# Context turns as transposes, four products at other steps, and the softmax reciprocals on GpSimd

## Chip, cores, metric

The kernel runs on one core of a Trainium2 chip. The metric is the device time of one execution in microseconds.

## What is computed

One transformer layer over 8 batches of 512 positions with 128 features: attention with 16 heads of 8, a layer norm, a mixture of 16 experts (8 chosen per position) with a shared net, and a second layer norm.

```python
x = L0_attn_embeddings                       # (8, 512, 128)
x = _layernorm(x + _L0_attn_ref(x, w_qkv))   # 16 heads of 8
x = _layernorm(x + _L0_ffn_ref(x, ...))      # 16 experts, 8 used, and a shared net
# in _L0_attn_ref
scores = jnp.einsum('bnqd,bnkd->bnqk', q, k) / jnp.sqrt(jnp.float32(h))
probs = jax.nn.softmax(scores, axis=-1)
ctx = jnp.einsum('bnqk,bnkd->bnqd', probs, v)
```

## The kernel before

All attention comes first, then all feed-forward. Attention takes batch after batch: the first one and the last one are written out, and the six between them are a hardware loop. A batch (a pass) has 4 units of 4 heads, and a unit has 16 steps (4 tiles of 128 positions times 4 heads), so a pass has 64 steps, numbered 0 to 63. The order of the work of each engine is written out by hand, and tables of step numbers at the top of the file say behind which step a rarer piece stands.

In step i, TensorE makes two score products. `score_q` (L1015) makes scores with queries on the partitions, for a unit two units ahead; VectorE takes the maximum of each row (`take_maximum`, L935). `score_k` (L1022) makes the transposed scores of the current unit, and ScalarE takes their exponentials (L889) into `probs`. The maxima of a unit are turned by TensorE (`turn_maxima`, L1059) behind the steps in `MAX_AFTER`, copied by ScalarE (`stage_shift`), split into a high and a low part by GpSimd (`split_shift`, L757 and L760), and written by two transfers of SyncE into rows of `q_aug` (L685), so that the next unit's exponentials come out shifted. TensorE waits for these transfers at the first step of that unit.

Score products for the maxima share four PSUM banks (`ps_bank` 0 to 2 and `ps_turned`) with the small products, in a ring: each use waits for the reader of the use four places before it (`bank_uses`, `wait_bank`). The exponentials' scores have three banks, `ps_k`. The small products are two projections of the next batch's queries and keys behind the steps in `QK_AFTER` (L1063), the projection of the values behind step 18 (L1071), the turns of the maxima and two turns of contexts.

`weigh_values` (L1035, four matrix products of two passes each) multiplies the exponentials of one tile with the values, behind the steps in `WEIGH_AFTER`. The values have a column of ones, so the sum of the exponentials comes along. The contexts of a pair of units stand transposed in `ps_sum`; ScalarE copies them (L849), TensorE turns them (`turn_context`, L338) behind steps 38 and 54 by a product with the identity, and ScalarE copies the result to `context_raw` (L349). VectorE takes the reciprocal of the sums two steps later (`invert_context`, L356), and GpSimd multiplies and adds the contexts to the residual stream (`add_context`, L365 and L373). The last pair is turned and added at the start of the feed-forward.

In the feed-forward each batch has 17 nets. TensorE makes the gate and up products (L1444, L1447), ScalarE the silu (L1328), GpSimd multiplies it with the routing weights (L1279), VectorE multiplies that with the up product (L1382), ScalarE and VectorE split the result into a high and a low part (L1308, L1369), and TensorE makes the down product (L1465 to L1468). GpSimd also takes the scale of the layer norm as a power of -0.5 (`take_scale`, L401).

## Time and profile before

| what | us |
|---|---|
| median of 3 runs | 678.55 (677.51 to 681.8) |
| profiled execution | 677.4 |
| its span, from its first to its last instruction | 675.7 |
| TensorE busy in the span | 655.9 |
| VectorE busy | 562.1 |
| ScalarE busy | 484.4 |
| GpSimd busy | 346.0 |

In the profile PE is TensorE, DVE VectorE, ACT ScalarE, POOL GpSimd and SP SyncE. Times of rows are counted from the span's start. L12 is line 12 of the kernel. The ends of matrix products are modelled, so neighbouring products overlap in the rows, and distances between starts are what can be trusted. An fp32 product appears as two instructions of one pass each.

### The profile page before, as it was taken

To read this page: it belongs to the slowest core of one execution; us is meant where nothing else is said; L and a number is where in the kernel's file an instruction comes from. 1 tells how busy PE (TensorE), PEld (TensorE's weight loads), DVE (VectorE), ACT (ScalarE), POOL (GpSimd) and SP (SyncE) were. 2 spreads that over 40 slices of the span, in tenths; PEclk is the share of its full clock that TensorE was granted. 3 is DMA by queue.
4 is the path that set the end of the run, shared out by engine and by line. 5 is a ranking of instruction groups with operands and counts; after the bars stand their busy time and mean duration, and the time that the engine had idled before them with its cause. 6 is when DMAs were issued, how large, how long until landed. Compare 5 with 4: busy or idle time off the path is not lost.

```text
span 675.7 us, 13837 instructions
## 1 busy us (share of the span) xinstructions
PE 655.9 (97%) x3704; PEld 386.0 (57%) x3704; DVE 562.1 (83%) x1145; ACT 484.4 (72%) x946; POOL 346.0 (51%) x418
## 2 busy tenths in 40 slices
PE   7899999999999999999999999999999999999995
PEld 3333343443434343434335888888788888888883
DVE  6979999999999999999954676868687786868675
ACT  2178888989989888889898656566655656565552
POOL 3043544526336263353442847666575757666563
PEclk9579999999999999999999999999999999999998
DMA  5345352522423233251104151240607051341601
GB/s 166 115 126 171 104 171 54 162 76 84 145 90 126 75 121 108 90 160 42 57 3 170 81 206 48 89 179 21 245 0 266 0 220 46 106 160 37 229 1 31
DMA packets 33500, 74.03 MB, mean 110 GB/s; under 512 B 3600, under 2 KB 13072, under 8 KB 29376
## 3 DMA queue, kind: packets, MB, share of 16 engines
q1 hardware_dynamic: 32384, 70.35, 30.4%
q0 software_dynamic: 1088, 3.34, 1.6%
q8 instruction: 13, 0.21, 0.1%
q14 instruction: 15, 0.12, 0.1%
HBM read 57.69 MB, written 15.47 MB: 108 GB/s over the span
## 4 chain that ended last, share of the span: by engine, by line
PE 74%; DVE 8%; ACT 6%; POOL 4%; issue 4%; DMA 2%; DVEq 0%; ACTq 0%; POOLq 0%; SPq 0%
PE ps_sum L1035 14%; PE ps_bank L1447 8%; PE ps_bank L1015 8%; DVE maxima L935 7%; PE ps_k L1447 5%; PE ps_turned L1015 5%; PE ps_bank L1444 4%; PE ps_k L1022 4%; PE ps_k L1468 4%; PE ps_k L1465 4%; PE ps_k L1466 4%; ACT probs L889 3%; POOL scaled L1279 3%; PE ps_bank L1063 3%; PE ps_k L1444 3%
## 5 line engine op out<-in xcount | busy, mean ns | idle before, releaser
L889 ACT ACTIVATE probs<-ps_k 128x512 f32<-128x512 f32 x500 | 266.5, 604 | 39.3 <-PE ps_k L1022 36.1
L935 DVE TENSOR_REDUCE maxima<-ps_bank 128x1 f32<-128x512 f32 x368 | 235.1, 683 | 10.5 <-PE ps_bank L1015 5.6
L1279 POOL TENSOR_TENSOR scaled<-silu,weights 128x512 f32<-128x512 f32 x128 | 165.5, 1294 | 105.1 <-ACT silu L1328 71.3
L1022 PE MATMUL ps_k<-q_aug,k_aug 32*128 32x512 f32 x500 | 159.5, 494 | 1.0 <-ACT probs L889 0.2
L1035 PE MATMUL ps_sum<-probs,v_ones 128*32 128x512 f32 x1024 | 136.6, 606 | 0.5 <-ACT probs L889 0.5
L1015 PE MATMUL ps_bank<-k_aug,q_aug 32*128 32x512 f32 x368 | 126.5, 498 | 4.5 <-DVE maxima L935 3.9
L1015 PEld LDWEIGHTS ps_bank<-k_aug,q_aug 32*128 32x128 f32 x368 | 51.3, 189 | 92.7 <-DVE maxima L935 73.7
L935 DVE TENSOR_REDUCE maxima<-ps_turned 128x1 f32<-128x512 f32 x144 | 98.4, 683 | 3.3 <-PE ps_turned L1015 2.7
L757 POOL TENSOR_TENSOR shift<-shift_raw,ones 16x128 fp32r<-16x128 f32 x31 | 13.8, 446 | 151.1 <-ACT shift_raw L854 151.1
L1022 PEld LDWEIGHTS ps_k<-q_aug,k_aug 32*128 32x128 f32 x500 | 68.3, 184 | 13.9 <-ACT probs L889 9.0
L1015 PE MATMUL ps_turned<-k_aug,q_aug 32*128 32x512 f32 x144 | 72.7, 505 | 2.4 <-DVE maxima L935 0.5
L1382 DVE TENSOR_TENSOR ps_bank<-scaled,ps_bank 128x512 f32<-128x512 f32 x64 | 44.3, 692 | 28.8 <-POOL scaled L1279 27.1
L1308 ACT CAST hidden_high<-ps_bank 128x512 fp32r<-128x512 f32 x72 | 42.3, 587 | 30.0 <-DVE ps_bank L1382 27.4
L1328 ACT ACTIVATE silu<-ps_bank 128x512 f32<-128x512 f32 x72 | 43.0, 597 | 24.7 <-POOL scaled L1279 13.7
L1328 ACT ACTIVATE silu<-ps_k 128x512 f32<-128x512 f32 x64 | 38.3, 598 | 23.1 <-PE ps_k L1447 21.1
L1015 PEld LDWEIGHTS ps_turned<-k_aug,q_aug 32*128 32x128 f32 x144 | 27.4, 190 | 47.3 <-DVE maxima L935 44.3
L1468 PE MATMUL ps_k<-hidden_low,nets_high 128*128 128x512 f32 x136 | 53.5, 393 | 0.2 <-DVE hidden_low L1369 0.2
L1465 PE MATMUL ps_k<-hidden_high,nets_low 128*128 128x512 f32 x136 | 53.6, 394 | 0.0
L1466 PE MATMUL ps_k<-hidden_high,nets_high 128*128 128x512 f32 x136 | 53.5, 393 | 0.0
L1369 DVE TENSOR_TENSOR hidden_low<-ps_bank,hidden_high 128x512 fp32r<-128x512 f32 x72 | 49.2, 684 | 0.0
L1382 DVE TENSOR_TENSOR ps_k<-scaled,ps_k 128x512 f32<-128x512 f32 x32 | 22.2, 693 | 22.0 <-POOL scaled L1279 20.5
L1035 PEld LDWEIGHTS ps_sum<-probs,v_ones 128*32 128x32 f32 x1024 | 20.2, 108 | 33.0 <-issue 25.5
(175 smaller groups left out, 1153.2 us busy)
## 6 DMA issues: line engine op xcount, KB each, us to landing
weights<-combine_rows SPq DMA_DIRECT2D x32, 1024.0 KB, 7.5
k_aug<-k_rows SPq DMA_DIRECT2D x31, 256.0 KB, 2.7
q_aug<-q_rows SPq DMA_DIRECT2D x31, 256.0 KB, 3.0
q_rows<-qk_high SPq DMA_DIRECT2D x16, 256.0 KB, 3.0
k_rows<-qk_high SPq DMA_DIRECT2D x16, 256.0 KB, 3.3
net_raw<-w_nets POOLq DMA_DIRECT2D x17, 192.0 KB, 3.3
xT_sb<-xT SPq DMA_DIRECT2D x8, 256.0 KB, 2.8
q_rows<-qk_low SPq DMA_DIRECT2D x8, 256.0 KB, 3.0
```

Source lines behind the costliest of these rows:

```text
L889: act.activation(probs[:, t, h, :], score_slot(i, last)[:], ACT.Exp, scale=ATT_SCALE).then_inc(exp_done, 1)
L935: dve.tensor_reduce(maxima[:, parity, TILES * h + t:TILES * h + t + 1], bank("q", (i - UNIT * AHEAD) % SCORES)[:], AX_X, ALU.max).then_inc ...
L1015: return pe.matmul(bank("q", (i - UNIT * AHEAD) % SCORES)[:], q_aug[rows, g, t * P:(t + 1) * P], k_aug[rows, g, :], start=True, stop=True) ...
L1022: return pe.matmul(score_slot(i, last)[:], k_aug[rows, g, t * P:(t + 1) * P], q_aug[rows, g, :], start=True, stop=True).then_inc(scores_k, 1)
L1035: last = pe.matmul(ps_ctx[32 * h:32 * (h + 1), :], v_ones[:, g, t, h, :], probs[:, t, h, :], start=opens, stop=closes)
L1279: pool.tensor_tensor(scaled[:, UP_BANK[s], :], silu[:, UP_BANK[s], :], r.weights[:, e, :], ALU.mult).then_inc(scaled_done, 1)
L1328: act.activation(silu[:, UP_BANK[s], :], ps_gate[s % 2][:], ACT.Silu).then_inc(silu_done, 1)
L1382: dve.tensor_tensor(ps_up[UP_BANK[n]][:], src, ps_up[UP_BANK[n]][:], ALU.mult).then_inc(hidden_done, 1)
L1447: return pe.matmul(dst[:], nets_high[:, s, j, :], x[half][:], start=False, stop=stop)
L1465: pe.matmul(ps_y[:], nets_low[:, n, 2, :], high, start=n == 0, stop=False)
L1466: pe.matmul(ps_y[:], nets_high[:, n, 2, :], high, start=False, stop=False)
L1468: pe.matmul(ps_y[:], nets_high[:, n, 2, :], low, start=False, stop=n == LAST).then_inc(down_done, 1)
```

## The change

Four things change. The context turns use TensorE's transpose in place of a product with the identity. Four step numbers change: the turn of the maxima behind step 6 goes to step 3, that behind step 33 to step 36, the first projection from step 5 to step 6, and the weighing of the third unit's last tile from step 51 to step 52. The reciprocal leaves VectorE: GpSimd takes a power of -1 of the 128x32 sums, in front of its multiplications, with a constant tile of -1 that it sets at the start. The helper `weighed_at` lists the tiles that are weighed behind a step.

```diff
-WEIGH_AFTER = [12, 15, 20, 23, 26, 29, 32, 35, 40, 43, 46, 51, 57, 60, 62, SCORES + 3]
-MAX_AFTER = [6, 20, 33, 54]
+WEIGH_AFTER = [12, 15, 20, 23, 26, 29, 32, 35, 40, 43, 46, 52, 57, 60, 62, SCORES + 3]
+def weighed_at(i):
+    return [divmod(n, TILES) for n, at in enumerate(WEIGH_AFTER) if at == i]
+MAX_AFTER = [3, 20, 36, 54]
-QK_AFTER = [5, 9]
+QK_AFTER = [6, 9]
...
 def turn_context(pe, c, ident, pair, odd, dst):
-        last = pe.matmul(dst[:, t * P:(t + 1) * P], c.context_T[:, odd, t * P:(t + 1) * P], ident[:],
-                         start=True, stop=True)
+        last = pe.transpose(dst[:, t * P:(t + 1) * P], c.context_T[:, odd, t * P:(t + 1) * P], ident[:])
...
-def invert_context(dve, c, pair, wait_ready):
-    dve.wait_ge(c.staged, pair + 1)
-    if wait_ready:
-        dve.wait_ge(c.ready, PAIR * pair)
-    dve.reciprocal(c.inverse[:], c.context_raw[:, :, :, HEAD]).then_inc(c.inverted, 1)
...
 def add_context(pool, c, stream, pair, b, second, wait_added=True):
+    pool.wait_ge(c.staged, pair + 1)
+    pool.tensor_tensor(c.inverse[:], c.context_raw[:, :, :, HEAD], c.minus_one[:], ALU.pow).then_inc(c.inverted, 1)
     pool.wait_ge(c.inverted, pair + 1)
...
+            pool.memset(c.minus_one[:], -1.0).then_inc(r.consts_set, 1)
...
-                        if at == CONTEXT_AFTER[0] + 2 and not first:
-                            invert_context(dve, c, 2 * b - 1, True)
-                        if at == CONTEXT_AFTER[1] + 2:
-                            invert_context(dve, c, 2 * b, not first)
...
-                        if i in WEIGH_AFTER:
-                            of, t = divmod(WEIGH_AFTER.index(i), TILES)
+                        for of, t in weighed_at(i):
...
-                    if s == 2 and first:
-                        invert_context(dve, c, 2 * BATCHES - 1, True)
```

TensorE in the loop body, steps 5 and 6 before: L1063 is the projection, L1015 and L1022 the two score products of step 6, L1059 the turn of the maxima; the other rows set registers for waits.

```order
L1047 REGISTER_ALU
L1105 ISA
L1063 MATMUL ps_bank<-xT_sb,w_sb 128x512
L1047 REGISTER_ALU
L1015 MATMUL ps_turned<-k_aug,q_aug 128x512
L1097 REGISTER_ALU
L1022 MATMUL ps_k<-q_aug,k_aug 128x512
L1047 REGISTER_ALU
L1058 ISA
L1059 MATMUL ps_bank<-ident,maxima 16x128
L1047 REGISTER_ALU
L1015 MATMUL ps_bank<-k_aug,q_aug 128x512
```

TensorE in the changed loop body, behind step 3 and in step 4 (lines are up to one lower there): L1034 is the weighing that closes the batch before, L1058 the turn of the maxima, L1014 and L1021 the score products.

```order
L1026 ISA
L1034 MATMUL ps_sum<-probs,v_ones 32x512 x4
L1046 REGISTER_ALU
L1057 ISA
L1058 MATMUL ps_bank<-ident,maxima 16x128
L1046 REGISTER_ALU
L1014 MATMUL ps_bank<-k_aug,q_aug 128x512
L1096 REGISTER_ALU
L1021 MATMUL ps_k<-q_aug,k_aug 128x512
L1046 REGISTER_ALU
L1014 MATMUL ps_bank<-k_aug,q_aug 128x512
L1096 REGISTER_ALU
```

The turn that followed a projection and one step now follows a weighing, and the projection comes one step later, with no turn behind it.

TensorE before, from step 33 to the weighing of step 35: the turn stands behind step 33.

```order
L1015 MATMUL ps_bank<-k_aug,q_aug 128x512
L1097 REGISTER_ALU
L1022 MATMUL ps_k<-q_aug,k_aug 128x512
L1047 REGISTER_ALU
L1058 ISA
L1059 MATMUL ps_turned<-ident,maxima 16x128
L1047 REGISTER_ALU
L1015 MATMUL ps_bank<-k_aug,q_aug 128x512
L1097 REGISTER_ALU
L1022 MATMUL ps_k<-q_aug,k_aug 128x512
```

TensorE in the changed program, from the weighing of step 35 to step 37: the turn stands behind step 36.

```order
L1034 MATMUL ps_sum<-probs,v_ones 32x512 x4
L1046 REGISTER_ALU
L1014 MATMUL ps_bank<-k_aug,q_aug 128x512
L1021 MATMUL ps_k<-q_aug,k_aug 128x512
L1046 REGISTER_ALU
L1057 ISA
L1058 MATMUL ps_bank<-ident,maxima 16x128
L1046 REGISTER_ALU
L1014 MATMUL ps_turned<-k_aug,q_aug 128x512
L1021 MATMUL ps_k<-q_aug,k_aug 128x512
```

The turn has moved past the weighing of step 35, so steps 33 to 35 stand without a gap.

GpSimd before, in the fourth unit of the loop body: L747 places values, L365 and L373 multiply and add the contexts, L780 and L782 split the weights of a net.

```order
L747 TENSOR_TENSOR v_ones<-v_stage,ones 128x16x8
L365 TENSOR_TENSOR context<-context_raw,inverse 128x4x32 x2
L370 REGISTER_ALU
L373 ISA
L373 TENSOR_TENSOR stream<-stream,context 128x4x64
L779 ISA
L780 ISA
L780 TENSOR_TENSOR nets_high<-net_raw,ones 128x384
```

GpSimd in the changed program, at the same place (lines are two higher).

```order
L749 TENSOR_TENSOR v_ones<-v_stage,ones 128x16x8
L362 TENSOR_TENSOR inverse<-context_raw,minus_ones 128x32
L367 TENSOR_TENSOR context<-context_raw,inverse 128x4x32 x2
L372 REGISTER_ALU
L375 ISA
L375 TENSOR_TENSOR stream<-stream,context 128x4x64
L781 ISA
L782 ISA
L782 TENSOR_TENSOR nets_high<-net_raw,ones 128x384
```

The power stands between the values' placing and the multiplications, and everything behind it in GpSimd's queue comes after it.

## Rows read from the trace of the kernel before

**Rows 1.** Busy time by stretch: start:end, length, busy us (instructions) per engine, clock, DMA.

```profile
158.40:199.60 41.20, 40.84 (x289) 16.50 (x288) 39.86 (x67) 36.98 (x77) 18.50 (x28) 1.00 0.35 107
...
24.00:44.00 20.00, 18.45 (x59) 7.11 (x63) 16.55 (x28) 8.87 (x17) 5.64 (x6) 0.54 0.26 79
...
405.00:443.00 38.00, 37.95 (x176) 30.70 (x175) 29.48 (x76) 23.09 (x44) 24.93 (x23) 1.00 0.27 102
```

**Rows 2.** Timeline of DVE, steps 4 to 11: start us, us, instruction [idle before].

```profile
161.01 1.29 DVE L935 TENSOR_REDUCE maxima<-ps_bank 128x1 f32<-128x512 f32 x2
162.50 0.69 DVE L935 TENSOR_REDUCE maxima<-ps_turned 128x1 f32<-128x512 f32 x1 [0.20 <-PE ps_turned L1015]
...
165.34 1.29 DVE L935 TENSOR_REDUCE maxima<-ps_bank 128x1 f32<-128x512 f32 x2 [0.30 <-PE ps_bank L1015]
```

**Rows 3.** Timeline of PE, the weighing behind step 3 to step 7.

```profile
159.49 1.06 PE L1035 MATMUL ps_sum<-probs,v_ones 128*32 128x512 f32 x8
160.48 0.49 PE L1015 MATMUL ps_bank<-k_aug,q_aug 32*128 32x512 f32 x1
...
160.92 1.12 PE L1063 MATMUL ps_bank<-xT_sb,w_sb 128*128 128x512 f32 x2
161.98 0.49 PE L1015 MATMUL ps_turned<-k_aug,q_aug 32*128 32x512 f32 x1
...
162.41 0.28 PE L1059 MATMUL ps_bank<-ident,maxima 128*16 128x128 f32 x1
162.62 0.50 PE L1015 MATMUL ps_bank<-k_aug,q_aug 32*128 32x512 f32 x1
```

**Rows 4.** Timelines of PE, ACT and DVE, steps 33 to 41.

```profile
179.77 0.28 PE L1059 MATMUL ps_turned<-ident,maxima 128*16 128x128 f32 x1
...
180.43 1.06 PE L1035 MATMUL ps_sum<-probs,v_ones 128*32 128x512 f32 x8
...
184.72 0.50 PE L1015 MATMUL ps_bank<-k_aug,q_aug 32*128 32x512 f32 x1
...
182.12 1.58 ACT L889 ACTIVATE probs<-ps_k 128x512 f32<-128x512 f32 x3
...
184.95 0.35 DVE L356 RECIPROCAL inverse<-context_raw 128x32 f32<-128x32 f32 x1
185.26 0.69 DVE L935 TENSOR_REDUCE maxima<-ps_bank 128x1 f32<-128x512 f32 x1
```

**Rows 5.** Timelines of PE and DVE, steps 51 to 57.

```profile
190.46 1.07 PE L1035 MATMUL ps_sum<-probs,v_ones 128*32 128x512 f32 x8
...
193.93 0.50 PE L1015 MATMUL ps_turned<-k_aug,q_aug 32*128 32x512 f32 x1
...
191.27 2.01 DVE L935 TENSOR_REDUCE maxima<-ps_bank 128x1 f32<-128x512 f32 x3
...
195.07 0.34 DVE L356 RECIPROCAL inverse<-context_raw 128x32 f32<-128x32 f32 x1
```

**Rows 6.** Groups by line and form, whole span: count, busy us, mean ns, idle before.

```profile
L338 PE MATMUL ps_bank<-ident,context_T 128*128 128x128 f32 x120 | 17.4, 288 | 0.0
...
L1474 PE MATMUL ps_turned<-ident,yT 128*128 128x128 f32 x32 | 4.8, 274 | 0.7 <-ACT yT L1301 0.7
...
L398 POOL TENSOR_TENSOR shifted<-moments,epsilon 128x4 f32<-128x4 f32 x16 | 3.2, 201 | 6.2 <-DVE moments L386 6.2
```

**Rows 7.** Chain that ended last, last pass: start us, us, what.

```profile
356.55 1.09 PE ps_bank L338 x8
```

**Rows 8.** Line L401, the power: ns min/median/max, first and last start.

```profile
L401 POOL TENSOR_TENSOR scale<-shifted,minus_half x16: 1006/1020/1357, 345.8 to 670.7; 128x4 f32<-128x4 f32 x16
```

**Rows 9.** Timeline of POOL, the next pass's first shift split.

```profile
204.70 0.45 POOL L757 TENSOR_TENSOR shift<-shift_raw,ones 16x128 fp32r<-16x128 f32 x1 [4.09 <-ACT shift_raw L854]
```

**Rows 10.** Timelines of DVE and PE, feed-forward, the bank ps_sum.

```profile
378.54 0.68 DVE L1369 TENSOR_TENSOR hidden_low<-ps_sum,hidden_high 128x512 fp32r<-128x512 f32 x1
...
382.33 0.40 PE L1444 MATMUL ps_sum<-x1T_high,nets_low 128*128 128x512 f32 x1
```

More of the change, by code:

```diff
@@ L289, in __init__ @@
         self.context_T = ctx.enter_context(nc.sbuf_tensor("context_T", [P, PAIR, SEQ], F32))
+        self.context = ctx.enter_context(nc.sbuf_tensor("context", [P, TILES, PAIR, GROUP, HEAD], F32))
         self.inverse = ctx.enter_context(nc.sbuf_tensor("inverse", [P, TILES * GROUP, PAIR], F32))
-        self.context = ctx.enter_context(nc.sbuf_tensor("context", [P, TILES, PAIR, GROUP, HEAD], F32))
+        self.minus_one = ctx.enter_context(nc.sbuf_tensor("minus_ones", [P, TILES * GROUP, PAIR], F32))
         self.context_raw = ctx.enter_context(nc.sbuf_tensor("context_raw", [P, TILES * GROUP, PAIR, HEAD + 1], F32))
@@ L831, in gpsimd @@
             pool.memset(r.minus_one[:], -1.0).then_inc(r.consts_set, 1)
+            pool.memset(c.minus_one[:], -1.0).then_inc(r.consts_set, 1)
             pool.memset(r.epsilon[:], EPS).then_inc(r.consts_set, 1)
             pool.wait_ge(v_pads_set, 1 + GROUPS)
-            pool.wait_ge(r.consts_set, 4)
+            pool.wait_ge(r.consts_set, 5)
             pool.wait_ge(v_staged, 1)
```

## Prediction

> **What bounds the kernel now.** The page's shares are means over stages, so the first view that I used was the table by stretch. One pass of the attention loop takes 41.2 us: TensorE (PE) busy 40.84, VectorE (DVE) 39.86, ScalarE (ACT) 36.98, GpSimd (POOL) 18.50, at a granted clock of 1.00. The feed-forward stretch 405:443 has PE busy 37.95 of 38 [rows 1]. Three engines near 41 in one loop means a ring: PE writes scores into four banks, DVE takes their maximum and so frees the bank, and PE writes further scores for ACT's exponentials. PE runs in program order, so a block of other products makes DVE wait, and DVE's lateness comes back as a late bank.
>
> So I read the timeline of the loop step by step, DVE and PE side by side (64 steps a pass; step n has a score product for maximum n, one for exponential n, and what is put behind them). The reader should look at the idle bracket of DVE and at what PE did just before. Four rules come out. Maxima follow each other by 0.60 us: two take 1.29, the last alone 0.69 (the row at 161.01). A maximum starts 0.53 after its score product (161.98 to 162.50). A weighing of values needs 1.00 from its start to the next product (159.49 to 160.48), a projection 1.06 (160.92 to 161.98), a turn of maxima 0.21 (162.41 to 162.62), and each starts 0.43 behind the step's last product [rows 2, 3]. A score product waits for the maximum four bank uses earlier.
>
> 64 maxima at 0.60 are 38.4 us; the other 2.8 us of a pass are DVE's waits, those at 162.50 and 165.34 among them, and two reciprocals.
>
> **The change part by part.** Times are of the pass that starts at 158.4; "late" and "early" are against it.
>
> *Turn 6 to 3, projection 5 to 6.* The weighing behind step 3 starts at 159.49 and lets the next product go at 160.48. Now the turn (0.21) stands there: product 4 at 160.69, maximum 4 at 161.22 instead of 161.01, maxima 5 and 6 at 161.82 and 162.42. Product 6 needs only maximum 3 and goes at about 161.0, so the projection behind it starts at 161.46 and product 7 at 162.52; maximum 7 at 163.05 just meets DVE's pace. Maxima 8 and 9 come at 163.65 and 164.25, the second projection starts at 163.59, product 10 at 164.65, maximum 10 at 165.18 instead of 165.34 [rows 2]. **0.15 us early**, and it stays: behind step 10 nothing changes until 33.
>
> *Turn 33 to 36.* Now it stands at 179.77, between score 33 and score 34 [rows 4]. Without it the weighing of step 35 starts 0.43 earlier (180.00 for 180.43, before the 0.15). Maximum 36 then meets DVE's pace. What is late next is ACT: it runs the exponentials 36 to 38 back to back (three in 1.58) and step 40's product waits for number 37. With the weighing 0.58 earlier, ACT's copy of the contexts in front of number 36 starts 0.44 earlier, where exponential 35 lets it, and the turn's staging copy, 0.15, now stands between 36 and 37: number 37 at 182.31 instead of 182.60 (182.12 + 0.48), so the weighing of step 40 and product 41 move from 184.72 to 184.39, maximum 41 from 185.26 to 184.93. **0.33 early in all**, 0.18 of it from here.
>
> *Reciprocal behind maximum 40.* It takes 0.35 of DVE at 184.95 [rows 4]. But maximum 41 starts 0.53 behind its product at 184.72, that is at 185.25: it would have waited anyway. By itself this removal gives **0**.
>
> *Weighing 51 to 52.* The weighing at 190.46 is followed by step 52 at 191.46. Now scores 52 run first (their bank is free with maximum 48), the weighing starts near 190.63, product 53 at 191.62, maximum 53 at 192.16. Before it is the last of three that begin at 191.27 and take 2.01 together, so 193.28 - 0.68 = 192.60 [rows 5]. **0.44 early in all.**
>
> *Context turn of step 54, reciprocal behind 56.* The turn is four transposes instead of eight passes. Product 56 at 193.93 does not wait for it but for maximum 54, so nothing is gained on it there. The reciprocal at 195.07 delays maximum 57 [rows 5], but maximum 58 waits for its product, which stands behind a weighing: 193.93 + 0.43 + 1.00 is 195.37, and 0.53 more is 195.90; the reciprocal, overlapping a little, and one maximum behind 195.07 come to the same time. **0** again; the 0.44 stays.
>
> *Transposes.* L338 has 120 instructions for 15 turns: eight a turn, 17.4 us of PE in all, 1.16 a turn. Other transposes here are one instruction per 128 columns: L1474 has 32 for eight batches, 4.8 us in all, 0.60 a turn [rows 6]. That is 0.56 us of PE less a turn, somewhat less where ends overlap: I take 0.45. In the loop this falls where ACT or a bank decides (steps 38 and 54). It counts in the last pass, where the turn of 1.09 lies on the chain that ended last [rows 7], and partly in the turn at the feed-forward's start.
>
> *Power on POOL.* One power of 128x32 per pair of contexts, in front of POOL's two multiplications. The trace has a power of 128x4 at 1020 ns median [rows 8]; an addition of 128x4 takes 201 [rows 6]. Bounds for 32 columns: 1.0 us, if the excess of 0.82 is paid once, and 0.20 + 8 x 0.82 = 6.8, if it is paid per column. No row decides; the nearest one is the power itself, so I take a value near it, 1.3, and keep 6.8 for the range. Cover: POOL is idle 4.09 us before the next pass's shift split (204.70, [rows 9]), and the copy that it waits for comes 1.9 earlier now, from ACT. Queued behind the power are the context's addition, the split of the next net's weights, its DMA issue, and that shift split, for which SP's two transfers and then step 16 wait. At 1.3 us it costs 0. In the feed-forward, POOL scales the nets' activations behind it: the low half made from ps_sum at 378.54 is done at 379.22 and PE uses that bank at 382.33 [rows 10], 3.1 us of cover: 0 as well.
>
> The Trainium skill ("GPSIMD Engine Reference", section 3.1 "Elementwise — side-by-side cycle accounting") counts about 2.6 cycles per element at 1.2 GHz and advises VectorE for elementwise work. By it the 28 further columns cost 0.06 us (an estimate), the power 1.1, and the sum stays; 1020 against 201 ns shows that a power is not priced by that rule.
>
> *What else moves.* The maxima's turn for the fourth unit comes 1.5 us later (181.3 for 179.77), and with it ACT's copy, POOL's split and SP's two transfers into q. No wait of PE on them stands out; bounds 0 and 1.5 a pass, I take 0. One more constant is set on POOL at the start, while it waits for v: 0.
>
> **Sum.** Six loop passes at 0.44: 2.6. First pass: its first part runs at a granted clock of 0.54 [rows 1], where the early steps' moves may lose what they gain; steps 33 and 51: 0.2. Last pass: 0.15 at the start and 0.45 for the turn: 0.6. Feed-forward turn: 0.2. Together 3.6 us. The profiled execution took 677.4 (span 675.7 and 1.7 around it): 673.8. The median of the runs, 678.55, is 1.15 above it, so the forecast is 675.0. Its own range is 672 to 678.
>
> **Rivals.**
> 1. *The power is paid per column, 6.8 us.* For: a software pow has no reason to be cheap per column. Against: nothing in the trace. It decides from about 3.1 us in the feed-forward and 4.1 in the loop. At 6.8, POOL comes free at about 207.4 instead of 200.6 (204.70 - 4.09), and the shift split is 2.7 late; the slack of its transfers is not read off, so 0 to 2.7 a pass, half of it taken: 1.35 - 0.44 = 0.9 a pass, 5.5 over six. The feed-forward loses 6.8 - 3.1 = 3.7. Less the 0.8 of the first and last pass: +8.4 on 678.55, 687: slower.
> 2. *The moves give nothing.* For: ACT and PE have a loop of their own (product, exponential, product three later) close to 0.60 a step, and my gains of 0.1 to 0.2 are near the error of such a replay. Against: the DVE waits at 162.50 and 165.34 are real idle time. 678.5.
> 3. *The reciprocals count in full.* For: DVE is busy 39.86 of 41.2. Against: maxima 41 and 58, above. 15 times 0.31 (184.95 to 185.26): 4.6 more, 670.4.
> 4. *The clock falls in the turns.* Stretch 405:443 has transposes of y, x1 and combine weights in it at a granted clock of 1.00 [rows 1], that is 2.4 GHz: against. A turn at 1.2 GHz would take 0.6 more, 16 turns 9.6, less the 3.6 of the sum: 685. The Trainium skill ("TensorE: Matmul & The Clock Gate", "Part 4: PE-mode transpose") says that the full clock does not engage for transposes; by that rule this rival comes, and the row speaks against it.
>
> **How the numbers follow.** Forecast 0.48 (675.0), rival 1 0.30 (687), rival 2 0.12 (678.5), rival 3 0.08 (670.4), rival 4 0.02 (685). A measurement here tells about 1% from no change: below 671.8 or above 685.3. Faster by more: most of rival 3 and the edge of the forecast, 0.07. Slower by more: somewhat over half of rival 1, and rival 4: 0.20. Within 1%: 0.73. The range reaches from the edge of rival 3 to the middle of rival 1, 671.5 to 686.5, because the power's cost is open between 1.0 and 6.8.
>
> **What would show it.** Right: a pass of 40.7 to 40.8 us; the turn right behind the weighing of step 3; no idle bracket on maxima 7 and 36; maxima 41 and 58 still start 0.53 behind their products although no reciprocal stands before them; 64 transposes for 128 passes; a power below 3 us; POOL still idle before the pass's first shift split. Wrong: a power near 7 us, POOL without idle time there, PE waiting for q_aug's shift transfers at step 16, and a hole in PE near 382 in the feed-forward. A pass still at 41.2 would show the moves to be worthless; one below 40.5 that DVE's own time decides.

## The result, and the profile after

The changed kernel takes 693.4 us (median of six runs, 687.8 to 699.5); the kernel before, beside it, 678.7. The ratio is 1.018, 95% interval 1.015 to 1.022: slower than before, and above the prediction's whole range, which ended at 686.5. Runs of one kernel differ here by the granted clock that their records show (0.974 to 0.977 where only the start is at half clock, down to 0.950 where more of the run is), so further down the medians stand beside the median of the runs at 0.974 or more.

The profiled execution took 687.8 us, its span is 686.1 (before: 677.4 and 675.7). Where the 10.4 us between the spans come from is read off the starts of each pass's first exponential and the end of each feed-forward batch's last down product:

| stretch | before | after | change | forecast |
|---|---|---|---|---|
| to the first exponential | 31.6 | 31.3 | -0.3 | 0 |
| first pass | 44.4 | 45.5 | +1.1 | -0.2 |
| six loop passes | 247.0 | 247.0 | 0.0 | -2.6 |
| last pass | 41.15 | 40.6 | -0.6 | -0.6 |
| last exponential to the end of the first feed-forward batch | 43.7 | 52.1 | +8.4 | -0.2 |
| seven further batches | 259.0 | 260.8 | +1.8 | 0 |
| rest | 8.8 | 8.8 | 0.0 | 0 |

The first question is the power, whose cost at this size no row of before showed ([rows 8] had 128x4 at 1020 ns). One line's view of the kernel after:

```profile
L362 POOL TENSOR_TENSOR inverse<-context_raw,minus_ones x16: 5438/5448/5475, 72.5 to 374.5; 128x32 f32<-128x32 f32 x16
```

It is 5.45 us, not 1.3: sixteen of them are 87 us more for GpSimd. The busy time by stretch answers to [rows 1]; a loop pass, then four pieces of the feed-forward's start, then the stretch shown of before:

```profile
158.97:200.22 41.25, 40.47 (x280) 15.59 (x280) 39.42 (x65) 36.70 (x76) 29.34 (x31) 1.00 0.33 106
364.40:376.40 12.00, 10.74 (x53) 7.57 (x51) 4.88 (x11) 9.18 (x19) 9.30 (x12) 1.00 0.88 351
376.40:383.00 6.60, 3.06 (x15) 2.00 (x13) 0.13 (x1) 0.75 (x2) 6.44 (x6) 1.00 0.00 0
383.00:390.00 7.00, 5.28 (x17) 4.52 (x17) 3.80 (x7) 3.77 (x8) 4.72 (x4) 0.51 0.00 0
390.00:400.00 10.00, 10.00 (x45) 8.15 (x44) 8.02 (x29) 5.12 (x9) 5.78 (x5) 1.00 0.00 1
405.00:443.00 38.00, 37.87 (x174) 30.40 (x173) 28.50 (x73) 23.05 (x43) 24.60 (x24) 1.00 0.27 109
```

In the third row POOL is the only engine that is busy throughout, with 6.44 of 6.60 us; PE has 3.06, all of it before 379.52, and DVE 0.13. In the fourth the granted clock is 0.51, that is 1.2 GHz for 2.4. What stands there, from the timelines of POOL, DVE, ACT and PE (answering to [rows 10]):

```profile
373.25 1.29 POOL L1277 TENSOR_TENSOR scaled<-silu,weights 128x512 f32<-128x512 f32 x1
374.50 5.45 POOL L362 TENSOR_TENSOR inverse<-context_raw,minus_ones 128x32 f32<-128x32 f32 x1
...
381.57 2.48 POOL L1277 TENSOR_TENSOR scaled<-silu,weights 128x512 f32<-128x512 f32 x2
...
382.87 0.69 DVE L1380 TENSOR_TENSOR ps_sum<-scaled,ps_sum 128x512 f32<-128x512 f32 x1 [7.00 <-POOL scaled L1277]
...
384.69 0.68 DVE L1367 TENSOR_TENSOR hidden_low<-ps_sum,hidden_high 128x512 fp32r<-128x512 f32 x1
...
383.60 0.59 ACT L1306 CAST hidden_high<-ps_sum 128x512 fp32r<-128x512 f32 x1 [6.44 <-DVE ps_sum L1380]
384.08 0.59 ACT L466 COPY x1T<-ps_turned 128x512 f32<-128x512 f32 x1
...
384.72 1.89 PE L483 MATMUL ps_turned<-gate_w,x1T 128*128 128x16 f32 x8 [5.20 <-ACT x1T L466]
```

Read it downwards: the power, with the multiplications and the addition of the contexts behind it, holds the next scaling of activations up to 381.57; DVE sits idle 7.00 us for it; hidden_low of ps_sum, done at 379.22 before, now starts at 384.69; PE is empty for 5.20. PE's releaser is named as ACT's copy of x1T, but that copy stands in ACT's queue behind a casting that waits for DVE. In the idle time the clock falls, and the gate's eight products take 1.89 us, where before had 0.96. Of the 8.4 us, 0.6 are also lost with VectorE's reciprocal for this pair (44.3 in the table of the experiments below). The other 7.8 are the power's: 6.83 us at half clock lose some 3.4 by an estimate (half of that time), and the remaining 4.4 are the hole.

In the loop the loss is small and lies in one place. POOL, at the end of a pass (answers to [rows 9]):

```profile
196.02 5.45 POOL L362 TENSOR_TENSOR inverse<-context_raw,minus_ones 128x32 f32<-128x32 f32 x1
...
206.07 0.63 POOL L776 DMA_DIRECT2D net_raw<-w_nets  x1 [0.67 <-POOL nets_low L784]
206.72 0.45 POOL L759 TENSOR_TENSOR shift<-shift_raw,ones 16x128 fp32r<-16x128 f32 x1
```

The 4.09 us of idle time before the shift split are gone. SP's loads of the next unit's k and q and its shift, and PE and DVE where they are used:

```profile
216.47 0.32 SPq L657 DMA_DIRECT2D k_aug<-k_rows  x1
216.85 0.42 SPq L660 DMA_DIRECT2D q_aug<-q_rows  x1
217.51 1.23 SPq L687 DMA_DIRECT2D q_aug<-shift  x2
...
219.88 0.49 PE L1014 MATMUL ps_bank<-k_aug,q_aug 32*128 32x512 f32 x1 [0.23 <-DVE maxima L938]
...
222.13 0.69 DVE L938 TENSOR_REDUCE maxima<-ps_bank 128x1 f32<-128x512 f32 x1 [0.46 <-PE ps_turned L1014]
```

The score product of step 32 waits for the loads of k and q; the bracket names a maximum instead, but by the trace this load of q lands at 219.76, 0.1 us ahead of the product. (In the second loop pass q lands at 137.22, and that product starts at 137.34.) Counted from the pass's first exponential, the load lands at 19.5 us here and at 16.7 to 16.9 in the kernel with VectorE's reciprocals, where the product does not wait for it. So maximum 33 has an idle bracket of 0.46 where it had none. In the first loop pass, before POOL's lateness has built up, the forecast's gain is there: 40.8 us; the later ones take 41.1 to 41.3.

### The profile page after: what moved, and what is told of

Its sections match the earlier page's. It is cut to its first block, busy times and chain, and to the rows that moved or that the text cites. A ratio compares the mean times of both kernels' runs of the same rounds, so it can differ in the third digit from the quotient of the medians.

```text
span 686.1 us, 13684 instructions
## 1 busy us (share of the span) xinstructions
PE 657.0 (96%) x3640; PEld 380.8 (56%) x3640; DVE 559.1 (81%) x1129; ACT 483.8 (71%) x946; POOL 433.4 (63%) x435
## 4 chain that ended last, share of the span: by engine, by line
PE 66%; DVE 12%; POOL 9%; issue 6%; ACT 4%; DMA 2%; DVEq 0%; POOLq 0%; ACTq 0%; SPq 0%
PE ps_sum L1034 12%; DVE maxima L938 11%; PE ps_bank L1443 8%; PE ps_bank L1014 7%; PE ps_k L1443 5%; POOL scaled L1277 4%; PE ps_bank L1440 4%; PE ps_turned L1014 4%; PE ps_k L1464 4%; PE ps_k L1462 4%; PE ps_k L1461 4%; PE ps_k L1021 3%; PE ps_bank L1062 2%; PE ps_k L1440 2%; ACT probs L892 2%
## 5 line engine op out<-in xcount | busy, mean ns | idle before, releaser
L938 DVE TENSOR_REDUCE maxima<-ps_bank 128x1 f32<-128x512 f32 x360 | 231.0, 682 | 17.0 <-PE ps_bank L1014 10.2
L1021 PE MATMUL ps_k<-q_aug,k_aug 32*128 32x512 f32 x500 | 160.4, 497 | 1.0 <-ACT probs L892 0.2
L1034 PE MATMUL ps_sum<-probs,v_ones 128*32 128x512 f32 x1024 | 137.5, 609 | 1.0 <-ACT probs L892 1.0
L1014 PE MATMUL ps_bank<-k_aug,q_aug 32*128 32x512 f32 x360 | 129.3, 502 | 4.7 <-DVE maxima L938 3.4
L1014 PEld LDWEIGHTS ps_bank<-k_aug,q_aug 32*128 32x128 f32 x360 | 51.7, 189 | 94.9 <-DVE maxima L938 75.3
L938 DVE TENSOR_REDUCE maxima<-ps_turned 128x1 f32<-128x512 f32 x152 | 103.6, 682 | 0.7 <-PE ps_turned L1014 0.3
L362 POOL TENSOR_TENSOR inverse<-context_raw,minus_ones 128x32 f32<-128x32 f32 x16 | 87.3, 5455 | 2.4 <-ACT context_raw L356 2.4
L1014 PE MATMUL ps_turned<-k_aug,q_aug 32*128 32x512 f32 x152 | 77.4, 509 | 4.2 <-DVE maxima L938 2.3
L1021 PEld LDWEIGHTS ps_k<-q_aug,k_aug 32*128 32x128 f32 x500 | 68.7, 185 | 15.1 <-ACT probs L892 8.9
L1380 DVE TENSOR_TENSOR ps_bank<-scaled,ps_bank 128x512 f32<-128x512 f32 x64 | 44.3, 692 | 30.4 <-POOL scaled L1277 28.7
L1326 ACT ACTIVATE silu<-ps_bank 128x512 f32<-128x512 f32 x72 | 43.0, 597 | 27.3 <-PE ps_bank L1443 16.9
L1014 PEld LDWEIGHTS ps_turned<-k_aug,q_aug 32*128 32x128 f32 x152 | 28.8, 190 | 45.7 <-DVE maxima L938 40.9
```

Source lines behind the costliest of these rows:

```text
L362: pool.tensor_tensor(c.inverse[:], c.context_raw[:, :, :, HEAD], c.minus_one[:], ALU.pow).then_inc(c.inverted, 1)
L938: dve.tensor_reduce(maxima[:, parity, TILES * h + t:TILES * h + t + 1], bank("q", (i - UNIT * AHEAD) % SCORES)[:], AX_X, ALU.max).then_inc ...
L1014: return pe.matmul(bank("q", (i - UNIT * AHEAD) % SCORES)[:], q_aug[rows, g, t * P:(t + 1) * P], k_aug[rows, g, :], start=True, stop=True) ...
L1021: return pe.matmul(score_slot(i, last)[:], k_aug[rows, g, t * P:(t + 1) * P], q_aug[rows, g, :], start=True, stop=True).then_inc(scores_k, 1)
L1034: last = pe.matmul(ps_ctx[32 * h:32 * (h + 1), :], v_ones[:, g, t, h, :], probs[:, t, h, :], start=opens, stop=closes)
L1326: act.activation(silu[:, UP_BANK[s], :], ps_gate[s % 2][:], ACT.Silu).then_inc(silu_done, 1)
```

## The experiments

**The power, taken out in pieces.** Four kernels, each from the kernel after: VectorE's reciprocals back everywhere; back for the last pair only; back in the loop only; and no reciprocal at all (the contexts are then multiplied by the constant, so the softmax is left without its normalisation).

```diff
 def add_context(pool, c, stream, pair, b, second, wait_added=True):
-    pool.wait_ge(c.staged, pair + 1)
-    pool.tensor_tensor(c.inverse[:], c.context_raw[:, :, :, HEAD], c.minus_one[:], ALU.pow)...
...
+                        if at == CONTEXT_AFTER[0] + 2 and not first:
+                            invert_context(dve, c, 2 * b - 1, True)
+                        if at == CONTEXT_AFTER[1] + 2:
+                            invert_context(dve, c, 2 * b, not first)
...
+                    if s == 2 and first:
+                        invert_context(dve, c, 2 * BATCHES - 1, True)
```

VectorE everywhere:

> The kernel after with the reciprocals back on VectorE in their old places (behind maxima 40 and 56 and in the feed-forward's step 2); transposes and moved steps stay. Theory P (the power's 5.45 us for 128x32 is the whole cause of the slowdown): the forecast's own sum then holds, 675.0 against 678.6 (3.6 less, of which 2.6 in six passes of 40.75 us), maxima 41 and 58 where they are in the kernel after, first down product of the feed-forward 43.5 us after the last exponential as before, no half clock there. Rival M (moves and transposes give nothing or cost): 678.5 or more. Rival C (something else than the power, such as the transposes, lowers TensorE's clock in the feed-forward): still near 685, with half-clock stretches there.

VectorE for the last pair:

> The kernel after, but the last pair's reciprocal (the one in the feed-forward) is VectorE's again; the fifteen powers of the loop stay. It prices the loop's powers. Theory P: the feed-forward's first batch is as before (43.5 us from last exponential to first down product instead of 52.1), attention as in the kernel after, where the moves' gain was given back pass by pass: 677 to 679. Rival (the loop's powers also cost what follows, by the clock): 683 or more. If the loop's powers were hidden: 675.

VectorE in the loop:

> The kernel after, with VectorE's reciprocals in the loop and the power for the last pair alone, at the feed-forward's start. It prices that one power. Theory P: attention 2.6 to 3.4 us shorter than after (passes of 40.75), the feed-forward's first batch still 8 us late and its later batches 0.25 longer each: 684 to 689, with a stretch of half clock behind the hole in TensorE. Rival (the feed-forward's loss comes from POOL's backlog out of the loop, not from this power): 675 to 678.

None:

> The kernel after without any reciprocal or power: the contexts are multiplied by a constant instead of the inverse sums, so the softmax is left without its normalisation. Beside the kernel with VectorE's reciprocals it prices these. Theory (maxima 41 and 58 wait for their products, and in the feed-forward VectorE has time): the same, 675.0, within 1 us. Rival 3 (the reciprocals count in full, 15 times 0.31): 4.6 less, 670.4. If the power hides perfectly nowhere, this is also the floor for any place of the reciprocal.

| kernel | us a pass | first feed-forward batch | median | at clock 0.974 or more | runs at 0.968 or less | ratio to before |
|---|---|---|---|---|---|---|
| before | 41.17 | 43.7 | 679.5 | 677.6 | 9 of 71 | |
| after | 41.17 | 52.1 | 693.4 | none | 6 of 6 | 1.018 [1.015, 1.022] |
| VectorE everywhere | 40.75 | 44.4 | 681.5 | 675.3 | 8 of 12 | 1.001 [0.998, 1.005] |
| VectorE, last pair | 41.19 | 44.3 | 680.7 | 677.9 | 4 of 10 | 1.004 [1.001, 1.008] |
| VectorE, loop | 40.76 | 52.4 | 689.1 | none | 3 of 4 | 1.016 [1.011, 1.022] |
| no reciprocal | 40.76 | 44.4 | 679.9 | 676.2 | 6 of 12 | 1.000 [0.997, 1.003] |

(The first feed-forward batch is counted from the last exponential to the end of the batch's last down product; the expectations name the same stretch by the first down product. Passes are means of the six of the loop. "Before" pools 71 runs beside these kernels and those of the next tables; its own times are of the execution profiled first.) Each half of the power has its own loss: 0.44 us a pass, 2.6 in the six, and 8 us in the feed-forward, half clock included. Leaving the reciprocal out gains nothing over VectorE's: 40.76 and 40.75. The rival by which reciprocals count in full is gone. And the forecast's pass, 40.76, is there, but the median is not: 681.5 for 675.0, as eight of twelve runs are at a mean clock of 0.968 or less. The profiled one, at 0.961, has a further stretch of half clock at the end of the attention:

```profile
158.14:198.89 40.75, 40.19 (x280) 15.67 (x280) 39.71 (x67) 36.64 (x76) 18.55 (x28) 1.00 0.33 108
352.10:369.20 17.10, 17.10 (x63) 5.48 (x64) 3.74 (x24) 9.96 (x20) 1.53 (x3) 0.50 0.14 54
```

**What a power costs.** VectorE's variant with single powers behind GpSimd's last work (`timed(n, ...)` is one such instruction, each waiting for the one before).

```diff
+            timed(4, base[:, 0:4], ALU.pow)
...
+            timed(64, base[:, 0:64], ALU.pow)
...
+            timed(32, base[:, 0:32], ALU.mult)
...
+            timed(32, base[:, 0:64].rearrange("p (n k) -> p n k", k=2)[:, :, 1], ALU.pow)
```

> The changed kernel with VectorE's reciprocals, and behind its last work on GpSimd single powers of -1 of 128x4, 8, 16, 32 and 64 contiguous columns, a product of 128x32, a power of 128x32 at a stride of two, and 128x4 again. Theory (so much a column): 1.02, 1.65, 2.9, 5.45 and 10.5 us, and 5.45 again at the stride. Rival (the sums' stride, 33 values, or their size makes the power slow, not their number): 1.3 to 2 us for 32 contiguous columns.

POOL's timeline; the sixth row is the product, the seventh the power at a stride of two:

```profile
678.75 1.05 POOL L1310 TENSOR_TENSOR width_found<-width_base,width_power 128x4 f32<-128x4 f32 x1
679.88 1.64 POOL L1310 TENSOR_TENSOR width_found<-width_base,width_power 128x8 f32<-128x8 f32 x1
681.60 2.90 POOL L1310 TENSOR_TENSOR width_found<-width_base,width_power 128x16 f32<-128x16 f32 x1
684.58 5.43 POOL L1310 TENSOR_TENSOR width_found<-width_base,width_power 128x32 f32<-128x32 f32 x1
690.08 10.54 POOL L1310 TENSOR_TENSOR width_found<-width_base,width_power 128x64 f32<-128x64 f32 x1
700.70 0.25 POOL L1310 TENSOR_TENSOR width_found<-width_base,width_power 128x32 f32<-128x32 f32 x1
701.03 5.43 POOL L1310 TENSOR_TENSOR width_found<-width_base,width_power 128x32 f32<-128x32 f32 x1
```

From 4 to 64 columns 9.5 us for 60: 158 ns a column and about 0.4 us besides, whatever the stride. A power of 128x32 costs 22 products of that size. Paid per column, as rival 1 had it (at 205 ns).

**Which of a pass's two powers.** VectorE everywhere, but the power for one pair of each pass.

```diff
+    if second == 1 and not (isinstance(pair, int) and pair == 2 * BATCHES - 1):
+        pool.wait_ge(c.staged, pair + 1)
+        pool.tensor_tensor(c.inverse[:], c.context_raw[:, :, :, HEAD], c.minus_one[:], ALU.pow)...
```

(`second == 0` in the other kernel.)

> The changed kernel with GpSimd's power for one pair of each pass only, the one turned at step 38; the pair turned at step 54 and the last pair have VectorE's reciprocal. Theory Q (GpSimd has idle time behind step 38, 2.2 us before its next shift split even with the power, and its queue is empty before step 54): passes of 40.75 us, as with no power. Rival (each power costs half of the 0.5 us a pass that both cost together): 41.0.

> The other way round: GpSimd's power for the pair turned at step 54 only, behind which the next pass's shift split, the split of q and k and SyncE's loads stand. Theory Q: passes of 41.2 to 41.3 us, as with both powers, and no idle time of GpSimd before the pass's first shift split. Rival: 41.0.

Behind step 38: 40.76 us a pass, one run at 676.1. Behind step 54: 42.46 in the first loop pass, then 41.1 to 41.4, one run at 686.6 (clock 0.963, with a stretch of half clock from 354.7). So one power of 5.45 us is free and its twin costs 0.5 us a pass; what counts is the queue behind it. A step table of the two kernels puts the 0.5 between maxima 32 and 33, 1.14 us apart for 0.62 in the kernel with VectorE's reciprocals; every other step is the same.

**The power on the kernel before.** Powers instead of reciprocals, order and turns unchanged.

> The kernel before with both powers of a pass and the last pair's on GpSimd, turns and order unchanged. Theory Q: the idle time before the shift split is 4.1 us here, so the split is 1.4 us late, while in the changed kernel 3.3 us cost 0.5 a pass, so about 2.8 are free: passes stay at 41.16 in the loop and the whole loss is the feed-forward's, 8 to 10 us: 685 to 688. Rival (GpSimd's lateness counts from the first): passes of 41.6, 688 to 691.

One run, 693.8 us, above both expectations: 41.3 to 41.5 us a pass in the loop from its second pass on, 45.8 in the first, 52.0 in the first feed-forward batch. The passes lie between the two expectations. In the first loop pass PE waits for a load (its timeline), and behind that wait the clock falls (the table by stretch), besides the fall in the feed-forward:

```profile
97.67 0.49 PE L1008 MATMUL ps_bank<-k_aug,q_aug 32*128 32x512 f32 x1 [1.59 <-DMA q_aug<-q_rows]
```

```profile
99.30:106.10 6.80, 6.80 (x37) 3.16 (x33) 3.87 (x6) 3.98 (x8) 1.34 (x3) 0.50 0.02 6
```

**Turns and order apart.** Each part alone on the kernel before, then both without the power and its constant tile.

```diff
-        last = pe.matmul(dst[:, t * P:(t + 1) * P], c.context_T[:, odd, t * P:(t + 1) * P], ident[:],
-                         start=True, stop=True)
+        last = pe.transpose(dst[:, t * P:(t + 1) * P], c.context_T[:, odd, t * P:(t + 1) * P], ident[:])
```

> The kernel before with the contexts' turns as four transposes, nothing else. Theory T (transposes are nearly free, and do not touch the clock): attention 0 to 0.5 shorter (the last turn), the feed-forward's batches 37.9 us, and as many runs near a mean clock of 0.966 as the kernel before has (5 of 29): 678 to 679. Rival G (the transposes lower TensorE's clock, as rival 4 had it, in the attention loop): most runs at 0.961 to 0.967, 682 or more, and a half-clock stretch in the profile's loop.

```diff
-WEIGH_AFTER = [12, 15, 20, 23, 26, 29, 32, 35, 40, 43, 46, 51, 57, 60, 62, SCORES + 3]
-MAX_AFTER = [6, 20, 33, 54]
+WEIGH_AFTER = [12, 15, 20, 23, 26, 29, 32, 35, 40, 43, 46, 52, 57, 60, 62, SCORES + 3]
+MAX_AFTER = [3, 20, 36, 54]
-QK_AFTER = [5, 9]
+QK_AFTER = [6, 9]
```

> The kernel before with the four step numbers changed (maxima's turns 6 to 3 and 33 to 36, projection 5 to 6, weighing 51 to 52), nothing else. Theory (the moves alone make the pass shorter): passes of 40.75 us in place of 41.16, 2.5 to 3 us less where the clock is whole. Rival B (it is the shorter, busier loop that is followed by a half-clock stretch, whatever the turns are made of): half of the runs or more at 0.961 to 0.967 again, median 679 to 682; by rival G of the transposes none more than before, median 676. Feed-forward: 37.9 us a batch if the 38.1 of the changed kernel comes with its new tile, 38.1 if it comes with the order.

> The kernel before with transposes and the four step numbers, but with VectorE's reciprocals, and without the new constant tile, so that all buffers lie where they lay. Against the changed kernel with VectorE's reciprocals (675.3 at a mean clock of 0.976, 684.1 at 0.961) it differs by the tile's place alone. If the tile's place costs the feed-forward its 0.2 us a batch: 37.9 us a batch, 673.5 at 0.976, 682.3 at 0.961. If not: 675.3 and 684.1. The share of runs at the lower clock as in that kernel (8 of 12).

| kernel | us a pass | later feed-forward batches | median | at clock 0.974 or more | runs at 0.968 or less | ratio to before |
|---|---|---|---|---|---|---|
| transposes alone | 41.16 | 37.86 | 679.3 | 677.2 (one run) | 3 of 12 | 1.002 [1.000, 1.004] |
| order alone | 41.43 | 37.86 | 679.2 | 679.0 | 1 of 12 | 1.001 [0.999, 1.002] |
| both | 40.74 | 37.86 | 678.0 | 673.4 | 6 of 12 | 0.999 [0.995, 1.002] |

The order alone makes the pass 0.26 longer, where 0.41 less was expected; the transposes alone leave it as it was; both together take 0.42 off. The reason stands in DVE's and PE's rows at steps 38 and 39; the order alone:

```profile
184.54 1.16 PE L338 MATMUL ps_bank<-ident,context_T 128*128 128x128 f32 x8
185.63 0.49 PE L1015 MATMUL ps_bank<-k_aug,q_aug 32*128 32x512 f32 x1
...
186.16 0.69 DVE L935 TENSOR_REDUCE maxima<-ps_bank 128x1 f32<-128x512 f32 x1 [0.47 <-PE ps_turned L1015]
```

and both:

```profile
181.85 0.66 PE L338 MATMUL ps_bank<-ident,context_T 128*128 128x128 f32 x4
182.44 0.50 PE L1014 MATMUL ps_bank<-k_aug,q_aug 32*128 32x512 f32 x1
...
182.31 1.36 DVE L934 TENSOR_REDUCE maxima<-ps_bank 128x1 f32<-128x512 f32 x2
```

In the new order the product of step 39 stands right behind the turn on the path: eight passes hold maximum 39 back by 0.5 us, four leave it 0.06 late. The later feed-forward batches but the last take 37.86 us in the kernels without the new tile (before, and these three) and 38.07 to 38.08 in all that have it, the power on the kernel before included. The last batch takes 31.9 without the tile and 32.4 with it. So the 1.8 us of the last rows come with the tile that shifts the buffers behind it, in some way that no run shows.

**The feed-forward's power in eight pieces.** Both parts, VectorE in the loop, the last pair's power as eight of 128x4, one behind each scaling from step 3 on.

```diff
+                    if 3 <= s < 11 and first:
+                        at = slice(2 * (s - 3), 2 * (s - 2))
+                        pool.wait_ge(c.staged, 2 * BATCHES)
+                        pool.tensor_tensor(c.inverse[:, at], c.context_raw[:, at, :, HEAD], ..., ALU.pow)...
```

> Transposes and the four step numbers on the kernel before, VectorE's reciprocals in the loop, and for the last pair GpSimd's power again, but in eight pieces of 128x4, one behind each of eight activations from step 3 of the feed-forward on, the contexts' addition behind them at step 11. Theory (a block of 5.45 us is longer than the 3.1 us of cover, a piece of 1.0 is not): first down product 43.5 to 44 us after the last exponential as with VectorE's reciprocal, no half-clock stretch there, 673.5 where the clock is whole. Rival (GpSimd's time there counts, wherever it stands, 8.2 us of it now): 51 or more, 682.

46.0 us from the last exponential, against 44.4 with VectorE and 52 with one block, and no half clock there; 676.7 median (ratio 0.999 [0.996, 1.002]), 676.5 at clock 0.974 or more. 8.5 us of power now cost 1.6, where 5.45 in one block cost 7.8, clock included. Not all of it hides, as it should have by the expectation, but the block is what did the damage.

**The half clock late in the attention.** First the length of a pass: both parts, and a memset on VectorE that holds each pass up.

```diff
+                        if at == 24 and not last:
+                            dve.memset(r.x1[:], 0.0)
```

> Transposes, the four step numbers and VectorE's reciprocals (the kernel with passes of 40.75 us and half of its runs at a mean clock of 0.968 or less), with one memset of 128x512 on VectorE behind maximum 24 of each pass but the last, into a buffer that is written again before its first use: VectorE and with it the pass is held up by 0.3 to 0.6 us, so passes of 41.1 to 41.3. Theory (the clock takes back what the shorter, busier pass gives): at most 2 of 12 runs at 0.968 or less, as with the kernel before (9 of 71), 677 where the clock is whole and a median near 678 to 679. Rival (the transposes themselves bring the half clock): half of the runs again, median 680 to 682.

41.12 us a pass, 3 of 12 runs at 0.968 or less, median 677.7: neither expectation. But the profiles show what stands ahead of the stretch. In the last pass all kernels with transposes have a pause of PE of 1.02 to 1.08 us (PE's timeline of VectorE everywhere); the kernel before has 0.53 there:

```profile
349.95 1.07 PE L1043 MATMUL ps_sum<-probs,v_ones 128*32 128x512 f32 x8 [1.04 <-ACT probs L897]
```

In the five profiles with 17 us of half clock there, it begins 2.2 to 2.5 us behind that pause's end. So two kernels more: both parts with that one turn (step 38 of the last pass) in eight passes again, which fills the pause, and the kernel before with that one turn as transposes, which makes it.

```diff
+        if isinstance(pair, int) and pair == 2 * BATCHES - 3:
+            last = pe.matmul(dst[:, t * P:(t + 1) * P], c.context_T[:, odd, t * P:(t + 1) * P], ident[:],
+                             start=True, stop=True)
+        else:
             last = pe.transpose(dst[:, t * P:(t + 1) * P], c.context_T[:, odd, t * P:(t + 1) * P], ident[:])
```

> Transposes, the four step numbers and VectorE's reciprocals, but the turn at step 38 of the last pass alone in eight passes again, so that TensorE is 0.5 us later there and waits 0.5 instead of 1.04 us for ScalarE behind it; passes of 40.75 us otherwise. Theory H (the half clock follows that pause): at most 2 of 12 runs at 0.968 or less, 673.5 where the clock is whole, median 674 to 676. Rival T (transposes or the shorter pass bring it): 5 to 7 of 12 again, median 678.

> The kernel before with one of its sixteen turns as transposes, that at step 38 of the last pass: passes of 41.16 us, and the pause of 1.04 us in the last pass. Theory H: 4 or more of 12 runs at 0.968 or less, a stretch of half clock behind 352, median 680 to 682. Rival T: as the kernel before, 1 or 2 of 12, 679.

With the pause filled (0.56 us left): 40.75 us a pass, 674.5 median of six runs (673.8 to 675.3), none below a clock of 0.974, ratio 0.993 [0.991, 0.996]. It is the one kernel whose whole interval lies below 1. At the same clock it is no faster than both (674.5 for 673.4, on another chip); what is gone is the runs at a lower clock. With the pause put into the kernel before (1.03 us in its profile): 4 of 12 at 0.968 or less, beside 4 of 17 of the kernel before on that chip, median 680.0; that settles nothing. Over all, the kernels timed in rounds that have the pause and not the feed-forward's block had 37 of 92 runs at 0.968 or less, those without the pause (before, the order alone, the pause filled) 16 of 123. The cut at 0.963 parts them better: the four profiled executions at 0.961 to 0.963 (VectorE everywhere, no reciprocal, the power behind step 54, the memset) all hold the 17 us, and of the timed runs 22 of 92 with the pause are at 0.963 or less, and 1 of 123 without. So the stretch goes with the turns as transposes. That the pause is what brings it is not shown: the kernel that fills the pause has no transposes in that turn either (none of its six runs at 0.963 or less), the kernel with that turn alone as transposes has one of twelve, most runs that have the pause keep the clock, and longer pauses of PE in other profiles were followed by no half clock (1.46 us at the start of the feed-forward in both, 1.48 in the first loop pass with the power behind step 54, 1.61 with the power in pieces).

## Why the prediction was wrong

*The step that failed* is "Power on POOL": "the nearest one is the power itself, so I take a value near it, 1.3", and "At 1.3 us it costs 0". It is 5.45, paid by the column. The bounds, 1.0 and 6.8, did hold it, and its rival was worked out and given 0.30; the error was to take "nearest" for a row at an eighth of the size, and so the end at which the size costs nothing. That row, five times an addition of the same 128x4, left open whether the excess is paid once or by the column. The Trainium skill ("GPSIMD Engine Reference", section 3.1 "Elementwise — side-by-side cycle accounting"), by which 28 columns more cost 0.06 us (an estimate), agrees with the product here (0.25 us for 128x32, against 0.20 for an addition of 128x4) and not with the power (4.4 us for the same 28); its advice to use VectorE holds, whose reciprocal takes 0.35.

*The price of a late POOL* was off in rival 1 too, both ways. In the loop it gave 1.35 a pass; 3.3 us of lateness of the shift split cost 0.5, since the load had slack, and the wait came at step 32, not 16. In the feed-forward it gave 3.7; it was 7.8, some 4.4 for the hole and 3.4 from the clock. The 3.1 us of cover at one bank did not count, as the scalings behind the block came late for every bank. That the clock would fall in the hole was in no rival.

*Moves.* Maximum 41 came 0.30 earlier (forecast 0.33), maximum 53 0.42 (0.44), the pass 0.42 (0.44), with VectorE's or no reciprocal. The early moves gave 0.10 for 0.15. So the term of the six passes was right (2.5 for 2.6) and the rival by which moves give nothing is out, but one attribution was wrong: "In the loop this falls where ACT or a bank decides (steps 38 and 54)" held for the old order only. In the new one the transposes are the condition: without them the moves lose 0.26 a pass.

*Reciprocals at nothing:* shown, by 40.75 with and 40.76 without. In VectorE's rows one stands before maxima 41 and 57, and the next maximum waits that much less.

*Transposes and the clock.* The Trainium skill ("TensorE: Matmul & The Clock Gate", "Part 4: PE-mode transpose") says that the full clock does not engage for transposes. The turns run at 0.59 to 0.66 us for four, at a granted clock of 1.00 in the pass's row, and the kernel with transposes alone took 41.16 us a pass; rival 4, as worked out, didn't come. What came instead is the 17 us at the end of the attention, in some executions: three of twelve runs with transposes alone are at 0.962 or 0.963, where the profiled executions hold that stretch, and one of the 105 of before. Whether the transposes or the pause that they leave bring it is open.

*First and last pass.* The last pass gained its 0.6, but did not keep it. In the feed-forward POOL's first scaling waits for the transfer of the routing weights; before, and in the kernel with both parts:

```profile
368.24 2.53 POOL L1279 TENSOR_TENSOR scaled<-silu,weights 128x512 f32<-128x512 f32 x2 [7.42 <-DMA weights<-combine_rows]
...
366.27 2.50 POOL L1278 TENSOR_TENSOR scaled<-silu,weights 128x512 f32<-128x512 f32 x2 [7.66 <-DMA weights<-combine_rows]
```

That is 45.2 and 45.4 us behind the last pass's first exponential, and from that exponential to the end of the first feed-forward batch it is 84.8 before, 85.0 with both and 84.9 with VectorE for the last pair. So the 0.8 that the forecast put on the last pass and the feed-forward's turn did not come in these profiles. The first pass lost 1.1, as 30.7 us of its start ran at half clock in this execution and 27.3 in the one of before; the loop's powers with VectorE for the last pair, at 27.3, has 44.0.

## What to carry to other kernels

Where two bounds of an unknown operation are far apart, and one row has it at another size, ask first what the excess over a plain operation scales with: bounds of 1.0 and 6.8 were worth more doubt than a sum of gains of 0.1. What a long instruction on an idle engine costs is set by what is queued behind it: the same 5.45 us cost nothing at step 38, 0.5 at step 54 and 8 in the feed-forward. And moves and shortenings aren't additive: a shorter turn that was worth nothing by itself turned a loss of 0.26 a pass into a gain of 0.42.

## What was not expected of the hardware

The granted clock fell to half in or behind pauses of TensorE, in some executions and not in others: in a pause of 5.2 us in three profiles of three with the block in the feed-forward (6.8 us at half clock), behind 1.59 in the power on the kernel before, behind 1.02 to 1.08 in five profiles at the end of the attention (17 us at half clock; the last pass takes 47 us for 40.6 or 41.1). That the short pauses bring it is not shown. With the turn that leaves the pause at the end of the attention in its slower form, the median was 674.5 in place of 678.0, and none of six runs was below 0.974. And with a constant tile of 128 bytes a partition, in front of other buffers, each later feed-forward batch took 0.2 us longer, and the last one 0.5.
